# Eight strips of zero rows written one by one behind row loads, not all ahead of one

## The diff under test

`write_pads()`, which issued all eight strips ahead of the load of block 14 (`j == U`, U = 14), becomes `write_pad(e)`, which issues one strip. It is called after the load of each of the blocks 14 to 21.

```diff
     def sync(sp):
-        def write_pads():
-            sp.wait_ge(S["pad_at_ready"], 1)
-            sp.wait_ge(S["consts"], 2)
-            for e in range(E):
-                row0 = sp.value_load(pad_at[0:1, e:e + 1], min_val=0, max_val=ZERO)
-                sp.dma_start(rows_dram[bass.ds(row0, P), :], pad_row[:, :]).then_inc(S["pads_sent"], 16)
+        def write_pad(e):
+            if e == 0:
+                sp.wait_ge(S["pad_at_ready"], 1)
+                sp.wait_ge(S["consts"], 2)
+            row0 = sp.value_load(pad_at[0:1, e:e + 1], min_val=0, max_val=ZERO)
+            sp.dma_start(rows_dram[bass.ds(row0, P), :], pad_row[:, :]).then_inc(S["pads_sent"], 16)
...
             if entry(j) == 0:
                 list_ready(half_of(j))
-            if j == U:
-                write_pads()
             if j >= U:
                 sp.wait_ge(ys_sent[u], 16 * (j // U))
             row0 = sp.value_load(table[0:1, half_of(j), 0, entry(j):entry(j) + 1], min_val=0, max_val=ZERO)
             if entry(j) == 0:
                 rows_ready(half_of(j))
             sp.dma_start(xs[:, u, :], rows_dram[bass.ds(row0, P), :]).then_inc(xs_loaded[u], 16)
+            if U <= j < U + E:
+                write_pad(j - U)
```

## The program it belongs to

```python
scores = xf @ router_w + router_b
probs = jax.nn.softmax(scores, axis=-1)
topk_p, topk_i = jax.lax.top_k(probs, K)                 # K = 2 of E = 8
gates = jnp.zeros((T, E), xf.dtype).at[jnp.arange(T)[:, None], topk_i].set(topk_p)
...
h = jnp.einsum('td,edh->teh', xf, w1) + b1[None]
gated = jax.nn.silu(jnp.einsum('teh,ehf->tef', h, wg) + bg[None]) * (jnp.einsum('teh,ehf->tef', h, wv) + bv[None])
y = jnp.einsum('tef,efd->ted', gated, w2) + b2[None]
out = jnp.einsum('ted,te->td', y, gates)
```

## The kernel as it stood

| | |
|---|---|
| time, median of 3 runs (lowest to highest) | 331.99 us (330.51 to 332.82) |
| profiled execution: its own time / its span | 332.61 us / 330.6 us |
| busy: TensorE / VectorE / GpSimd / ScalarE | 89% / 70% / 50% / 44% of the span |
| mean granted clock of TensorE | 0.974 of full speed |
| TensorE busy in 206 to 223 us | 17.00 of 17.00 us |
| TensorE busy in 223 to 228 us | 2.02 of 5.00 us |

### One profiled run, no edit

How to read it: one execution, slowest core, us unless ns; L and a number is a source line. 1 busy time by engine, 2 the same in 40 slices (tenths; PEclk the granted TensorE clock), 3 DMA queues, 4 the chain that set the end, 5 groups by cost and what they waited for, 6 DMA issues and landing times.

```text
span 330.6 us, 7149 instructions
## 1 busy us (share of the span) xinstructions
PE 294.9 (89%) x1739; PEld 237.7 (72%) x1739; DVE 231.7 (70%) x1012; ACT 144.2 (44%) x465; POOL 164.8 (50%) x187
## 2 busy tenths in 40 slices
PE   0889999999999999999998988996999999999910
PEld 0557677788777787778876765885888888888810
DVE  1524374679788797877889796784776677776883
ACT  1244343625337252371520324662666666666600
POOL 3000002021163656636747775775677777676650
PEclk9979999999999999999999999997999999999985
DMA  7751423050211810001101113433333234325946
GB/s 206 261 175 29 149 70 108 0 161 14 82 48 29 287 44 25 25 18 42 34 25 50 43 41 92 107 113 95 105 98 102 83 100 114 97 79 149 332 160 249
DMA packets 29919, 33.39 MB, mean 101 GB/s; under 512 B 5064, under 2 KB 23836, under 8 KB 29626
## 3 DMA queue, kind: packets, MB, share of 16 engines
q1 hardware_dynamic: 24608, 23.64, 24.3%
q0 software_dynamic: 4352, 8.60, 7.6%
q10 hardware_dynamic: 922, 0.71, 0.6%
HBM read 21.69 MB, written 11.68 MB: 101 GB/s over the span
## 4 chain that ended last, share of the span: by engine, by line
PE 63%; DVE 10%; issue 7%; SPq 6%; DMA 5%; POOL 5%; ACT 2%; DVEq 0%; POOLq 0%; ACTq 0%
PE bank L1821 7%; PE bank L1189 6%; PE bank L1106 6%; PE bank L1199 4%; PE bank L1801 4%; PE bank L1796 4%; PE bank L1797 4%; PE bank L1810 4%; PE bank L1174 3%; PE bank L1181 3%; POOL rows_dram L429 3%; PE bank L1101 3%; SPq L1560 2%; SPq L1557 2%; PE bank L1791 2%
## 5 line engine op out<-in xcount | busy, mean ns | idle before, releaser
L1505 POOL DMA_INDIRECT moe_dram<-ys,xs x71 | 70.0, 987 | 28.7 <-issue 18.8
L429 POOL DMA_INDIRECT rows_dram<-row,slot x56 | 55.7, 994 | 24.6 <-issue 13.5
L1821 PE MATMUL bank<-w_all,gatedt 128*128 x284 | 44.1, 278 | 0.1
L1593 ACT ACTIVATE silu<-bank 128x256 f32<-128x256 f32 x71 | 27.3, 384 | 31.6 <-PE bank L1801 31.6
L1736 DVE SCALAR_TENSOR_TENSOR ys<-b_all,xs,bank 128x128 f32<-128x128 f32 x71 | 24.7, 348 | 22.6 <-issue 20.7
L1753 DVE SCALAR_TENSOR_TENSOR gated<-bank,xs,silu 128x256 f32<-128x256 f32 x71 | 34.3, 482 | 7.1 <-ACT silu L1593 2.7
L1821 PEld LDWEIGHTS bank<-w_all,gatedt 128*128 128x128 f32 x284 | 37.7, 193 | 0.3 <-issue 0.3
L1796 PE MATMUL bank<-w_high,x_high 128*128 x71 | 34.4, 485 | 0.7 <-ACT x_high L1580 0.7
L440 POOL TENSOR_TENSOR frstd<-fvar,minus_half 128x2 f32<-128x2 f32 x7 | 5.0, 707 | 52.4 <-DVE fvar L812 52.4
L1189 PE MATMUL bank<-zhat,const 121*128 121x256 f32 (+1 forms) x128 | 29.6, 383 | 0.1
L1801 PE MATMUL bank<-w_high,x_low 128*128 x71 | 28.9, 407 | 0.2
(11 more groups left out here) (203 smaller groups left out, 617.1 us busy)
## 6 DMA issues: line engine op xcount, KB each, us to landing
xs<-rows_dram SPq DMA_DIRECT2D x71, 66.0 KB, 1.9
xc<-in_x SPq DMA_DIRECT2D x8, 256.0 KB, 2.8
wgv<-in_wg SPq DMA_DIRECT2D x8, 256.0 KB, 2.8
wgv<-in_wv SPq DMA_DIRECT2D x8, 256.0 KB, 3.1
xt<-in_xt SPq DMA_DIRECT2D x4, 512.0 KB, 4.7
xt<-moe_dram SPq DMA_DIRECT2D x8, 256.0 KB, 4.2
moe_dram<-ys,xs POOLq DMA_INDIRECT x71, 2.4
const<-in_const SPq DMA_DIRECT2D x1, 1123.0 KB, 9.1
```

Source lines behind the costliest of these rows:

```text
L429: pool.indirect_dma_start(rows_dram, bass.IndirectOffsetOnAxis(ap=slot[:, f % 2, 2 * t + k:2 * t + k + 1], axis=0), row[:, f % 2, t, k, :] ...
L1505: pool.indirect_dma_start(moe_dram, bass.IndirectOffsetOnAxis(ap=xs[:, u, C + 1:C + 2].bitcast(U32), axis=0), ys[:, u, :], None, bounds_ch ...
L1593: act.activation(silu[:, j % 2, :], bank_h[j % 2][:, 0:HID], ACT.Silu).then_inc(S["silu_done"], 1)
L1821: last = pe.matmul(bank_y[j % 2][:, 0:C], gatedt[:, j % 2, h * P:(h + 1) * P], w2_all[:, bass.ds(e * (2 * C) + h * C, C)], start=(h == 0), ...
```

## Forecast, written ahead of the run

The prediction took TensorE to set the end where the change acts, at one expert block every 1.47 us, with GpSimd the second narrow place; 331.99 - 5.1 + about 0.5 = 327.4 us, range 326.0 to 330.2.

## On the chip

The edit saved 0.96% of the run time.

The changed kernel takes 328.42 us (median of 13 runs, 327.42 to 329.80) beside 331.99 us for the kernel before (13 runs, 329.58 to 334.02). The two medians lie 3.6 us apart. The ratio is an estimate of its own and not their quotient: 0.9904, 95% interval 0.9879 to 0.9930, which is 3.2 us less, between 2.3 and 4.0 us. The text goes by this ratio. The profiled execution has a span of 326.4 us (before: 330.6).

What follows compares the result with a forecast made beforehand.

Steps and rivals of the forecast that it cites:

- the whole 5.1 us go: TensorE, blocks 13 to 17: four steps take 10.97 us instead of 5.88; the change was to recover all 5.1 us.
- a delay of 0 to 0.3 us at block 22: Load 22, last behind a strip, lands at 234.5 to 235.1; TensorE wants it at 234.9, pausing 0 to 0.3 us.
- the predicted 232.6: SP's issue time for load 22: 214.7 + 8 x 2.24, with loads 15 to 22 coming every 2.24 us.
- The other forecast delay: Block 41's rows arrive at 262.1 to 262.8, after GpSimd's scatter of block 27 near 256.1; may cost 0 to 0.3 us.
- the forecast 262.8: Time at which TensorE was to come to block 41 in the changed kernel.
- the forecast 0.5 us: About 0.5 us added back in the sum, after possible pauses of 0 to 0.3 us at blocks 22 and 41.
- The price of a pair: A load and a strip in turn on SP: loads 15 to 22 come every 2.24 us, slower than TensorE uses them.

## Afterwards

### Why the prediction was right, and which of its sizes failed

The change moved eight writes of zero strips, which SP had issued in one batch ahead of the row load of block 14, to behind the row loads of blocks 14 to 21, one each. The forecast was 327.4 us, 4.6 us less than before, with a range of 326.0 to 330.2. Measured were 328.42 us and a ratio of 0.9904 (0.9879 to 0.9930), so 3.2 us less. The forecast gave a chance of 0.73 to a gain of over 1%; the measured 0.96% lies just under that, with an interval that reaches to both sides.

**The cause is the pause of TensorE at block 14, and it is shown.** In the kernel before SP issued the strips from 214.7 on, 1.12 us each, and block 14's load only at 223.69; TensorE, which does a block every 1.47 us there, stood idle for 2.92 us. In the changed kernel that load is issued before 215, and block 14 follows block 13 after 1.47 us. It is not enough to move the strips back by one load: with all eight in one batch right behind block 14's load, TensorE paused 2.48 us at block 15, and the kernel took 331.05 us, ratio 0.9992 (0.9968 to 1.0015). The cost of the batch is that loads are held up for 9 us while TensorE has few blocks in hand. A batch still further back, with more blocks in hand, was not tried.

**The step that failed is "the whole 5.1 us go", a size read from one execution.** The 5.1 us were the steps from block 13 to 17 above four of 1.47 us. In two more profiles of the unchanged kernel they were 1.95 and 4.5 us, a mean of 3.8 us over the three; the execution of the first profile had taken 332.61 us, 0.6 us above the median. Two parts of it vary. First, the pause ends when SP's load lands, and begins when TensorE is done with block 13. In the two later profiles TensorE came to block 13 by 0.8 and 1.1 us later, and the pause swallowed that delay: in one a pause of 1.18 us was left, while in the other, where the load itself landed late (used 3.5 us after its issue, beside 2.5 us in the first profile), 2.55 us were left. What made TensorE late stays open. About half of the delay stood before the expert blocks began, and a lower clock behind that (0.75 and 0.79 of full speed from 200 to 206 us) does not explain the rest by itself, as TensorE was early in an execution of the changed kernel with 0.72 there.

Secondly, the slow steps behind the pause (clock 0.57 and 0.65 of full speed from 228 to 232 us, a mix of the levels of 1.2 and 2.4 GHz) came in two of the three. Behind a pause of 2.48 us in the kernel with the batch behind block 14 they did not come, nor where matmuls filled the pause. The Trainium skill (TensorE: Matmul & The Clock Gate, "What's actually happening") says that the chip judges TensorE's activity at times that run on by themselves, so that the moment of a change varies; these traces agree in so far as the clock from 200 to 206 us was 1.00, 0.75 and 0.79 in three executions of the same kernel. The pauses, with a fall behind 2.92 and 2.55 us and none behind 2.48 us, cannot tell this from an effect of their length. What sets the fall in a given execution is left open, and so is whether the pause brings it about.

**What is given back is smaller than the size of that error.** The forecast was a delay of 0 to 0.3 us at block 22, because SP takes 2.2 us for a load and a strip in turn while TensorE takes 1.47 us a block. The mechanism holds: in one execution of the change loads 21 and 22 landed as TensorE came, and it lost 1.0 us at blocks 21 to 23. In the other TensorE was 1.2 us later and lost nothing there (0.1 us at block 15). With a strip behind every third load only, nothing was lost at these blocks. Load 22 was issued at 233.46, not at the predicted 232.6: the chain of eight pairs slipped by 0.9 us, more than its margin. Of this 0.6 us is one load whose DMA instruction took 0.93 us, not 0.33.

Little of this 1.0 us is idle time ahead of the transposes that wait. Behind a wait for rows the next step took 1.95 to 1.97 us in four traces, 0.48 to 0.50 above the usual, however short the wait. TensorE's queue reads the next block's expert number from SBUF into a register (L1784) between two of a block's matmuls (L1797 and L1801). In the usual step the read begins 0.3 us ahead of the block's transpose; behind a wait it begins 0.2 to 0.3 us after it. The kernel before shows both, for the transposes at 221.67 and at 226.22, and the idle time of the weight load behind the late read:

```profile
L1784 PEldq TENSOR_LOAD <-table x1: 299/299/299, 221.4 to 221.4; - x1
...
L1784 PEldq TENSOR_LOAD <-table x1: 297/297/297, 226.5 to 226.5; - x1
...
227.09 0.19 PEld L1801 LDWEIGHTS bank<-w_high,x_low 128*128 128x128 f32 x1 [0.48 <-issue]
```

From L1797 to the second matmul behind the read it then takes 0.78 us instead of 0.46, so 0.3 of the 0.48 us stands there. At blocks 21 and 22 of the changed kernel it takes 0.81 and 0.79 us, so some 0.7 of the 1.0 us stands behind this read. No run moved the read.

The other forecast delay was 0 to 0.3 us at block 41, whose load waits until GpSimd's scatter of block 27 has freed its buffer. It did not come in either execution, though the scatter of block 27 started at 256.28 in the first, where 256.1 was forecast. But TensorE came to block 41 only at 263.92 and 264.16, not at the forecast 262.8, so this step was not put to the test. With one strip to three loads TensorE came at 262.05, and the step behind block 41 took 1.90 us, 0.4 above the usual: there the delay shows, a little above its forecast, though the trace lists no wait for it.

So the sum, from means: 3.8 us lost before, against 1.0 and 0.1 us in the two executions of the change, a mean of 0.55. That this mean matches the forecast 0.5 us is luck, as it came at one place only and almost all of it in one execution. The difference of 3.3 us is close to the measured 3.2 us (2.3 to 4.0). Three and two executions are few, and the means are worth no more than that.

The price of a pair was read from rows: each issue on SP holds a read of the row number from SBUF into a register (TENSOR_LOAD), 0.27 us in the median, beside 0.33 us of the DMA instruction. The Trainium skill (DMA: Bandwidth & Descriptors, "Latency and other measured facts") puts the floor of such a read at about 0.6 us, by which a pair would take an estimated 2.9 us (2.24 + 2 x 0.33). The measurement decides: 2.24 us by the kernel before, and 2.40 us in the mean in the changed kernel, with 2.21 to 2.39 us in five of seven pairs and 2.96 and 2.59 us in the other two.

### What to carry to other kernels

A batch of small DMAs on the queue that also feeds a ring of buffers costs what exceeds the blocks in hand when it starts; give each a place behind a load, and work out where load and extra together run slower than the consumer. A wait whose end is set by another engine (here SP) absorbs delays of the waiting engine before it, so its length in one profile is not what its removal brings: profile the kernel before two or three times and take the mean. If a filled or moved wait changes the time by other than its size in the trace, doubt the one trace first. Where an engine's queue reads a register behind such a wait, look whether that read then stands in the open, as it did here; reading it ahead of the wait was not tried.

### What the runs showed of the hardware that was not expected

- A wait of TensorE for rows cost a further 0.48 us in the step behind it, at full clock, of which 0.3 us stand behind a register read that the wait delays: 1.95 us instead of 1.47 behind pauses of 2.92, 2.48 and 1.18 us, and 1.97 us where the idle time was too short to be listed.
- In three executions of one kernel the loss around one wait was 5.1, 1.95 and 4.5 us. The two extra profiles' executions took 330.38 and 333.09 us; of the 2.7 us between them, 2.5 us (4.5 - 1.95) are in that wait and the steps behind it.
- Each call of a 128 x 256 f32 matmul appears as two records and took 0.44 us in a row of twelve (5.34 us), twice what was reckoned from a count of records.
